# An audio tower: every attention computes its scores once and turns the probabilities, with mask on VectorE and maxima subtracted on GpSimd

**Trace summary.** One profiled execution on the slowest core, in us unless ns is written; L12 is line 12 of the kernel. 1 busy time (PEld: TensorE's weight loads), 2 busy tenths in 40 slices (PEclk: granted clock), 3 DMA queues, 4 the chain that ended last, 5 costly groups with the idle time before them and its releaser, 6 DMA issues. The chain is left out here.

```text
span 4168.4 us, 70285 instructions
## 1 busy us (share of the span) xinstructions
PE 3288.1 (79%) x23447; PEld 2211.3 (53%) x23448; DVE 2096.3 (50%) x4123; ACT 1232.3 (30%) x2459; POOL 1201.5 (29%) x935
## 2 busy tenths in 40 slices
PE   7589981658997599999813999578888777669999
PEld 3357761325775367777612998234333333255777
DVE  0444437313444335555452433578888888731443
ACT  2222110001211122222221443265555555413222
POOL 0102110101211123343255222056556555510221
PEclk9698875777888899999756999688898889769999
DMA  1000000671000200000152111311122222100000
GB/s 46 12 1 0 0 2 10 83 90 14 0 0 11 90 1 0 0 0 0 36 147 57 49 49 42 107 52 53 52 52 58 54 52 52 27 19 0 9 10 11
DMA packets 239716, 140.29 MB, mean 34 GB/s; under 512 B 169073, under 2 KB 212275, under 8 KB 239616
## 3 DMA queue, kind: packets, MB, share of 16 engines
q1 hardware_dynamic: 225952, 120.84, 12.7%
q0 software_dynamic: 12192, 14.43, 1.2%
q10 hardware_dynamic: 1472, 3.85, 0.3%
HBM read 103.54 MB, written 35.44 MB: 33 GB/s over the span
## 5 line engine op out<-in xcount | busy, mean ns | idle before, releaser
L2436 DVE TENSOR_TENSOR_SCAN ssm_state<-ssm_dA,ssm_dBx 128x372 f32<-128x372 f32 x512 | 434.6, 911 | 103.2 <-ACT ssm_dA L2225 82.4
L2131 POOL TENSOR_TENSOR ssm_dBx<-ssm_du,ssm_bc_wide 128x1488 f32<-128x1488 f32 x128 | 426.8, 3339 | 196.7 <-DVE ssm_state L2436 195.3
L2310 PE MATMUL ssm_y<-ssm_hC,top_ident 128*128 128x512 f32 (+1 forms) x768 | 406.9, 673 | 96.5 <-DVE ssm_hC L2441 89.2
L2225 ACT ACTIVATE ssm_dA<-ssm_delta,ssm_decay 128x368 f32<-128x368 f32 x512 | 276.9, 564 | 191.8 <-DVE ssm_state L2436 180.4
L2310 PEld LDWEIGHTS ssm_y<-ssm_hC,top_ident 128*128 128x128 f32 x768 | 157.8, 216 | 312.7 <-issue 163.6
L2441 DVE TENSOR_TENSOR ssm_hC<-ssm_state,ssm_c_wide 128x1488 f32<-128x1488 f32 x128 | 218.1, 1704 | 5.2
L643 ACT ACTIVATE dattn_probs<-dattn_scoresT 93x372 f32<-93x372 f32 x256 | 108.1, 472 | 357.3 <-PE dattn_scoresT L556 357.3
L570 PE MATMUL dattn_outputs<-dattn_v,dattn_probs 93*93 (+1 forms) x2048 | 187.9, 234 | 0.0
L570 PEld LDWEIGHTS dattn_outputs<-dattn_v,dattn_probs 93*93 93x93 f32 x2048 | 184.5, 165 | 3.6
L489 POOL TENSOR_TENSOR rattn_q<-rattn_q_all,rattn_only 128x372 f32<-128x372 f32 x64 | 51.7, 807 | 456.6 <-PE rattn_scoresT L556 246.5
L1409 POOL TENSOR_TENSOR dattn_square<-dattn_square,top_minus_half 93x16 f32<-93x16 f32 x32 | 92.7, 2896 | 281.9 <-DVEq L1485 281.9
(11 more groups left out here) (552 smaller groups left out, 7224.9 us busy)
## 6 DMA issues: line engine op xcount, KB each, us to landing
ssm_bc_wide<-bc_rows SPq DMA_DIRECT2D x128, 372.0 KB, 4.2
route_stage<-in_L_ffn_W SPq DMA_DIRECT2D x32, 512.0 KB, 4.4
qkv_rows<-rattn_rows SPq DMA_DIRECT2D x32, 288.0 KB, 3.1
rattn_heads<-qkv_rows SPq DMA_DIRECT2D x96, 96.0 KB, 4.9
moe_sent<-top_blank SPq DMA_DIRECT2D x1, 8060.0 KB, 27.2
tiles_x_in<-moe_sent SPq DMA_DIRECT2D x31, 260.0 KB, 2.6
ssm_state<-moe_back SPq DMA_DIRECT2D x32, 160.0 KB
tok_frames<-in_frames ACTq DMA_DIRECT2D x8, 376.0 KB, 8.7
```

The costliest lines, as they stand in the source:

```text
L2131: pool.tensor_tensor(dBx[:, k % 2, :, :], du[:, :, :], bc_wide[:, q % BUFS, 0, k % 2, :].unsqueeze(1).broadcast_to([P, CC, GT]), ALU.mult) ...
L2225: act.activation(by_utterance(dA[:, ring(k, c), 0:GT])[:, :, 1:], by_utterance(delta[:, c, :])[:, :, 1:], ACT.Exp, scale=decay[:, c, k:k + ...
L2310: mm = pe.matmul(ps_y[:, at], ident[:, :], hC[:, k % 2, :, :].rearrange("p c t -> p (c t)")[:, at], start=(k == 0), stop=(k == N - 1), ski ...
L2436: dve.tensor_tensor_scan(state[:, k % 2, c, :], dA[:, ring(k, c), 0:GT], dBx[:, k % 2, c, :], 0.0, ALU.mult, ALU.add).then_inc(scanned, 1)
```

**Timings so far.**

| stretch (us) | stage | PE | DVE | ACT | POOL | clock | L570 records |
|---|---|---|---|---|---|---|---|
| 500 to 550 | gattn, 16 maps | 49.16 | 20.66 | 9.74 | 9.70 | 0.86 | 160 |
| 1100 to 1150 | rattn, 16 maps | 49.16 | 21.46 | 10.07 | 10.12 | 0.89 | 160 |
| 1700 to 1750 | dattn, 32 maps | 49.77 | 29.92 | 11.57 | 18.99 | 1.00 | 192 |
| 4000 to 4050 | eattn, 16 maps, no mask | 48.76 | 20.94 | 12.23 | 10.11 | 1.00 | 176 |

**Task.**

```
att = einsum('bhtd,bhsd->bhts', q, k) * scale
att = where(tril(ones((T, T))), att, -inf)      # not in the experts' attention
att = softmax(att, axis=-1)
y = einsum('bhts,bhsd->bhtd', att, v)
return merge_heads(y) @ Wproj + bproj
```

**Modification.** The products for the transposed scores, for the mask, and for the subtraction of the maxima are gone, and so is the turning of the maxima. The selection of one map in a group of channels moves from the queries to the keys, so that one product with 372 columns gives the scores of four maps at once. With a mask, VectorE reads the two units of a pair from PSUM, adds the mask and writes them to SBUF, then takes the row maxima from there; GpSimd subtracts the maxima; ScalarE takes the exponential in place. Without a mask (eattn) VectorE takes the maxima and subtracts them, both from PSUM. TensorE then transposes the probabilities map by map into PSUM, and ScalarE copies them to SBUF as the stationary operand of the product with the values, which stays as it was. The probabilities of the next utterance are made while the current one is turned and weighed. The diff is cut to the buffers, the mask, and the work of the five engines:

```diff
...
-        self.negmax = s.sb("negmax", [P, maps])
-
-        self.split = s.sb("split", [P, self.parts, 2 * HEADS], BF16)
-        self.maxT = s.sb("maxT", [P, self.parts, T], BF16)
-        self.probs = s.sb("probs", [P, 4, GT])
+        self.negmax = s.sb("negmax", [P, 2, self.pairs, 8])
+        self.soft = s.sb("soft", [P, 2, self.pairs, 2, GT])
+        self.probs = s.sb("probs", [P, 2, 2, GT])
...
+    if a.causal:
+        pool.memset(a.mask[:, :], 0.0).then_inc(a.const_ready, 1)
+        pool.wait_ge(a.const_ready, 2)
+        mask = a.mask[:, :].rearrange("p (j t) -> p j t", j=4)
+        pool.affine_select(out=mask, in_=mask, compare_op=ALU.is_ge, fill=MASKED, base=0, pattern=[[0, 4], [-1, T]],
                            channel_multiplier=1).then_inc(a.const_ready, 1)
-        pool.wait_ge(a.const_ready, 5 + part)
...
     def cut(b, buf, c):
 
-        pool.wait_ge(a.scoredT, a.units * b + (c + 1) * a.units // DC)
-        pool.tensor_tensor(a.q[:, buf, c, :, :],
-                           a.q_all[:, c, bass.ds(b * T, T)].unsqueeze(1).broadcast_to([P, a.variants, T]),
+        if not isinstance(b, int) or b >= 2:
+            pool.wait_ge(a.scored, a.units * (b - 2) + (c + 1) * a.units // DC)
+        pool.tensor_tensor(a.k[:, buf, c, :, :],
+                           a.k_all[:, c, bass.ds(b * T, T)].unsqueeze(1).broadcast_to([P, a.variants, T]),
                            a.only[:, :].unsqueeze(2).broadcast_to([P, a.variants, T]), ALU.mult)
-        pool.tensor_copy(a.k[:, buf, c, :], a.k_all[:, c, bass.ds(b * T, T)]).then_inc(a.cut_ready, 1)
-
-    def step(b, buf):
-        cut(b + 1, 1 - buf, 1)
-        if root is not None:
-            root(b - 1)
-        cut(b + 2, buf, 0)
-
-    cut(0, 0, 0)
-    cut(0, 0, 1)
-    cut(1, 1, 0)
-    cut(1, 1, 1)
-    cut(2, 0, 0)
+        pool.tensor_copy(a.q[:, buf, c, :], a.q_all[:, c, bass.ds(b * T, T)]).then_inc(a.cut_ready, 1)
+
+    def shift(b, buf, p):
+
+        if a.causal:
+            rows = a.soft[0:T, buf, p, :, :].rearrange("p h (j t) -> p (h j) t", j=4)
+            pool.wait_ge(a.maxed, a.pairs * b + (p + 1))
+            pool.tensor_tensor(rows, rows, a.negmax[0:T, buf, p, :].unsqueeze(2).broadcast_to([T, 8, T]),
+                               ALU.add).then_inc(a.shifted, 1)
+
+    def utterance(b, buf, first, cutting):
+        for p in range(a.pairs):
+            shift(b + 1, 1 - buf, p)
+            if p == 1 and root is not None and not first:
+                root(b - 1)
+            if cutting and p % (a.pairs // DC) == 0:
+                cut(b + 2, buf, p * DC // a.pairs)
+
+    for b in range(2):
+        for c in range(DC):
+            cut(b, b, c)
+            if b == 0 and c:
+                for p in range(a.pairs):
+                    shift(0, 0, p)
+    utterance(0, 0, True, True)
     with pool.Fori(0, B // 2 - 2) as i:
         for j in range(2):
-            step(2 * i + j + 1, 1 - j)
-    step(B - 3, 1)
-    cut(B - 1, 1, 1)
+            utterance(2 * i + j + 1, 1 - j, False, True)
+    utterance(B - 3, 1, False, True)
+    utterance(B - 2, 0, False, False)
     if root is not None:
-        for b in (B - 3, B - 2, B - 1):
-            root(b)
-
-
-def attention_pe(pe, a, ident, ident16, w_out, before_out=None, extra_out=None):
...
     def scores(b, buf, p):
-        if 2 * p % (a.units // DC) == 0:
-            pe.wait_ge(a.cut_ready, DC * b + (2 * p * DC // a.units + 1))
-        pe.wait_ge(a.maxed, b * a.units + (2 * p + 2))
-        if a.causal:
-            for half in range(2):
-                pe.matmul(a.ps_s[0:T, half, 0:GT], ident16[:, 0:T], a.mask_q[:, :, :], start=True, stop=False,
-                          skip_group_check=True)
-        for j in range(4):
-            for half in range(2):
-                c, _, v = a.place(2 * p + half)
-                rows = slice(half * P // 2, (half + 1) * P // 2)
-                mm = pe.matmul(a.ps_s[0:T, half, j * T:(j + 1) * T], a.q[rows, buf, c, v + j, :], a.k[rows, buf, c, :],
-                               start=not a.causal, stop=True, skip_group_check=True)
-                if j == 3:
-                    mm.then_inc(a.scored, 1)
-
-    def turn_max(b, first):
-        pe.wait_ge(a.split_ready, b + 1)
-        if not first:
-            pe.wait_ge(a.added, b - 1)
-        for part in range(a.parts):
-            mm = pe.transpose(a.ps_g[0:2 * HEADS, 0, :].bitcast(BF16)[:, part * P:part * P + T], a.split[0:T, part, :],
-                              ident16[0:T, 0:T])
-        mm.then_inc(a.max_turned, 1)
-
-    def scores_t(b, buf, p):
-        pe.wait_ge(a.probs_ready, b * a.units + (2 * p + 2))
+        if p % (a.pairs // DC) == 0:
+            pe.wait_ge(a.cut_ready, DC * b + (p * DC // a.pairs + 1))
+        pe.wait_ge(a.evacuated, a.pairs * b + (p + 1))
         for half in range(2):
             c, _, v = a.place(2 * p + half)
             rows = slice(half * P // 2, (half + 1) * P // 2)
-            pe.matmul(a.ps_t[0:T, half, 0:GT], a.k[rows, buf, c, :], a.q[rows, buf, c, v:v + 4, :], start=True,
-                      stop=False, skip_group_check=True)
-        if p == 0:
-            pe.wait_ge(a.maxT_ready, b + 1)
+            pe.matmul(a.ps_s[0:T, half, 0:GT], a.q[rows, buf, c, :], a.k[rows, buf, c, v:v + 4, :], start=True,
+                      stop=True, skip_group_check=True).then_inc(a.scored, 1)
+
+    def turn_probs(b, buf, p):
+        pe.wait_ge(a.exp_ready, a.pairs * b + (p + 1))
+        pe.wait_ge(a.probs_ready, a.pairs * b + (p + 1))
         for half in range(2):
             for j in range(4):
-                part, row = divmod(a.first_map(2 * p + half) + j, HEADS)
-                mm = pe.matmul(a.ps_t[0:T, half, j * T:(j + 1) * T], a.sel[:, row, :], a.maxT[:, part, :],
-                               start=False, stop=True, skip_group_check=True)
-            mm.then_inc(a.scoredT, 1)
-
-    def weigh(b, buf, w):
-        if w == 0:
+                mm = pe.transpose(a.ps_t[0:T, half, j * T:(j + 1) * T], a.soft[0:T, buf, p, half, j * T:(j + 1) * T],
+                                  ident[0:T, 0:T])
+        mm.then_inc(a.probs_turned, 1)
+
+    def weigh(b, buf, p):
+        if p == 0:
             pe.wait_ge(a.outputs_read, b + 1)
-        pe.wait_ge(a.probs_ready, b * a.units + (w + 3))
-        for j in range(4):
-            m = a.first_map(w) + j
-            if a.banks_o == 1:
-                h, bank = m, buf
-            else:
-                h, bank = m // 2, m % 2
-            mm = pe.matmul(a.ps_o[0:T, bank, h * (HD + 1):(h + 1) * (HD + 1)], a.probs[0:T, w % 4, j * T:(j + 1) * T],
-                           a.v[0:T, b, h, :], start=True, stop=True, skip_group_check=True)
+        pe.wait_ge(a.probs_ready, a.pairs * b + (p + 2))
+        for half in range(2):
+            for j in range(4):
+                m = a.first_map(2 * p + half) + j
+                if a.banks_o == 1:
+                    h, bank = m, buf
+                else:
+                    h, bank = m // 2, m % 2
+                mm = pe.matmul(a.ps_o[0:T, bank, h * (HD + 1):(h + 1) * (HD + 1)], a.probs[0:T, p % 2, half, j * T:(j + 1) * T],
+                               a.v[0:T, b, h, :], start=True, stop=True, skip_group_check=True)
         mm.then_inc(a.weighed, 1)
 
     def turn_ctx(b, buf, first):
...
     def utterance(b, buf, first, last, second=False):
-        pairs = a.units // 2
-        for p in range(pairs):
+        for p in range(a.pairs):
             if not last:
                 scores(b + 1, 1 - buf, p)
-            if p == pairs - 1 and not first:
+            turn_probs(b, buf, p)
+            if p == a.pairs - 1 and not first:
                 turn_ctx(b - 1, 1 - buf, second)
-            scores_t(b, buf, p)
             if p:
-                weigh(b, buf, 2 * p - 2)
-                weigh(b, buf, 2 * p - 1)
-            if p == pairs - 1 and not first:
-                project(b - 1, second, False)
-        weigh(b, buf, a.units - 2)
-        weigh(b, buf, a.units - 1)
-        if not last:
-            turn_max(b + 1, False)
+                weigh(b, buf, p - 1)
+            elif not first:
+                weigh(b - 1, 1 - buf, a.pairs - 1)
+            if p == a.pairs - 1 and not first:
+                project(b - 1, second)
 
...
+    def exponential(b, buf, p):
+        act.wait_ge(a.shifted, a.pairs * b + (p + 1))
+        act.activation(a.soft[0:T, buf, p, :, :], a.soft[0:T, buf, p, :, :], ACT.Exp, scale=a.exp_scale).then_inc(a.exp_ready, 1)
+
+    def take_probs(b, p):
+        act.wait_ge(a.probs_turned, a.pairs * b + (p + 1))
+        act.wait_ge(a.weighed, a.pairs * b + (p + 1))
+        act.activation(a.probs[0:T, p % 2, :, :], a.ps_t[0:T, :, 0:GT], ACT.Copy).then_inc(a.probs_ready, 1)
 
...
     def utterance(b, buf, first, last):
-        for w in range(a.units):
-            n = b * a.units + w
-            act.wait_ge(a.scoredT, n + (2 * a.units + 1))
-            act.wait_ge(a.weighed, n + 1)
```

(147 more changed lines are left out.)

6 lines of the change are left out of this document (3 added, 3 removed).

**Predicted.** TensorE was taken to bound every attention loop. Gains of about 95 us (gattn, rattn), 5 us (eattn) and 20 us (dattn) sum to 120 us, giving 4060 us, range 3985 to 4145 us.

**After the run.** New time over old: 0.996, so close to no change.

The change takes the kernel from 4175.26 to 4155.24 us (medians of 16 executions each); the ratio is 0.996 with a 95% interval of 0.9947 to 0.9972. The profiled executions have spans of 4168.4 and 4152.7 us.

| stage | before (us) | after (us) | difference (us) |
|---|---|---|---|
| gattn | 317.9 | 225.9 | -92.0 |
| rattn | 320.5 | 229.7 | -90.8 |
| dattn | 528.6 | 723.9 | +195.3 |
| eattn | 288.5 | 263.6 | -24.9 |

What follows compares the result with a forecast made beforehand.

Steps and rivals of the forecast that it cites:

- TensorE sets the pace in every attention loop: All attention loops: TensorE is busy 48.8 to 49.8 of 50 us, while no other engine passes 30.
- The products removed outweigh the transposes by about 0.3 us a pair, and with the clock recovering in part an utterance of the 16-map attentions gains 1.5 us: gattn and rattn: TensorE saves about 0.3 us a pair, 1.5 us an utterance, over 64 utterances about 95 us.
- The experts' attention gains about 5 us: eattn: with no mask to lose, it gains perhaps 5 us.
- The differential attention gains about 20 us, at 15.5 to 16.5 us an utterance: dattn: 15.5 to 16.5 us an utterance instead of 16.7, as VectorE and GpSimd fill up; about 20 us over 32.
- VectorE and GpSimd block each other, as the strongest way to the other side: dattn: a 19 us chain per utterance, while the clock eats gattn's and rattn's gain; about 4250 us; chance of slower 0.10.

**Why the prediction was wrong.**

The main cause of the measured outcome: in the differential attention the new code makes TensorE wait for VectorE whenever its clock is up, five times by 2.1 us, behind a small product that takes up to 2.37 us beside GpSimd instead of 0.23, and three times by less. After each of these waits the clock falls to 1.2 GHz and stays there, for up to 133 us. Over the loop of that attention the clock averages 0.54 where it was 0.96. The waits themselves are only 13.2 us, but the loop grows from 529 to 724 us, and that takes back 195 of the 208 us that the other three attentions gain.

- *TensorE sets the pace in every attention loop.* Right, and after the change too: in the low stretches of the differential attention it is busy 130.00 of 130.00 us. Only in the short stretches at full clock does it wait for VectorE there. What the prediction did not ask is at which clock TensorE would set the pace.
- *The products removed outweigh the transposes by about 0.3 us a pair, and with the clock recovering in part an utterance of the 16-map attentions gains 1.5 us.* The direction was right, the term was mis-sized by half: it gained 3.0 us, from 10.0 to 6.97, and the gated attention and that of layer 1 gained 183 us, not 95. Eight transposes of 93 x 93 take 0.73 us, not the 1.25 us taken from two transposes of the context up to the next product's start. That start is not a measure of the transposes alone: ahead of the wide scores the pair took 0.31 us, ahead of the products with the values, after the change, 0.21 us. The removed products were put at 1.2 us a pair; their starts in the trace of before lie 1.25 us apart in the gated attention and 1.40 us in the differential one. And the clock, which the prediction counted only in part, went from 0.87 and 0.88 over 280 us of the loops to 1.00 in the stretches of 50 us shown after the change. In the trace of before it falls behind the turning of the maxima, where TensorE idles 0.37 us in one utterance (clock 0.59 from 514 to 516 us, 0.50 from 516 to 520 us), and that turning is gone. That this is why the clock rose was not tested by itself.
- *The experts' attention gains about 5 us.* It gained 25. The transposes, cheaper than counted by 0.5 us a pair, are enough for that (1.0 us in an utterance of two pairs, an estimate from the 1.25 and 0.73 us); no run tests it by itself.
- *The differential attention gains about 20 us, at 15.5 to 16.5 us an utterance.* This is the step that failed: it lost 195 us, at 22.6 us an utterance. The prediction saw that VectorE and GpSimd would fill up there and that VectorE's operations stretch beside GpSimd, but it took the clock for granted and so priced a wait at its own length. The waits came to 13.7 us in the whole loop; TensorE's busy time grew from 525.6 to 710.1 us, and that is the clock, as the next figure shows. Two terms behind it were mis-sized as well. TensorE's own work at full clock takes 12.7 us an utterance, as the run without the normalization shows (406 us in 32 utterances), not the 15.3 us that are left of 16.7 when the 1.4 us counted for four pairs are taken off; and VectorE was busy 14.2 us an utterance (453.9 us in the loop), not 12.5. So at full clock VectorE no longer fits behind TensorE. With the 2.1 us of waiting at their own length an utterance would take 14.8 us, an estimate, and still less than the 16.5 us of before.
- *VectorE and GpSimd block each other, as the strongest way to the other side.* Blocking came, but by its own length it is worth the 14.8 us just estimated and not 19 us; the 22.6 us came through the clock of this stage. The clock of the others rose.

What shows the cause. With the old code in the differential attention alone the kernel took 3953 us beside 4171 before, so the loss lies in that stage. With the normalization left out there, and TensorE's products the same, the stage took 447 us and the kernel 3884, and the clock was 0.99 over 300 us: the new mix of products can hold the clock. With a wait of 1.0 us in some of the utterances of the gated attention, 20.3 us of waits in all, that loop went from 226 to 341 us, at a clock of 0.69 in its middle: such a wait costs far more than itself. Folding the scaling by lambda away removed the one wait that the trace showed, and yet the kernel took 4148 us, since a wait of 1.05 us for a stretched VectorE operation then stood ahead of each fall of the clock, and one of 1.35 to 1.57 us behind it. When the difference of the maps was moved to PSUM as well, so that two VectorE operations took 0.42 us again instead of 1.53 and 1.69 beside GpSimd, the two waits shrank to 1.04 us together, the stage to 550 us and the kernel to 3985.

What these runs do not show is a rule for the clock. In the experts' attention waits of up to 0.35 us left it at 1.00 over 160 us, while one of 0.34 us ahead of them was followed by a fall. And in the run without the normalization it fell twice, for 17 and for 38 us, while TensorE was busy all the time and the trace shows no wait.

On the stretching, the Trainium skill, "SBUF — State Buffer", section "SBUF: two separate sides", says that VectorE operations with two SBUF inputs and GpSimd operations that read SBUF take turns on a shared pair of ports, each for a whole instruction. The trace agrees: 1.53 and 1.69 us with both inputs in SBUF, 0.42 us with one in PSUM and the same work on GpSimd.

On the clock, the Trainium skill, "TensorE: Matmul & The Clock Gate", section "A second HAM failure mode: psum-queue depth-cycling", tells of short idle times between groups of products that make the clock swing between its levels. The trace of the run with the difference in PSUM agrees, with 1.04 us of waiting in an utterance, after which the clock is low for some 7 us of every 17. The experts' attention, with its waits of up to 0.35 us, does not swing over 160 us.

What stays open: why the low level lasts so much longer in one case than in another, and that length is most of the price. After the change it lasted from 13 to 133 us at a time, with TensorE busy throughout; with the difference in PSUM some 7 us; with the subtraction moved to VectorE, and waits of 1.3 us in all in a raised stretch, some 55 us. Whether the new mix of products, with its transposes, has a part in how slowly the clock comes back is not tested. The subtraction moved off GpSimd brought in another wait and did not settle how much of the loss is the stretching alone.

**What to carry to other kernels.**

Where TensorE sets the pace, price a new wait on it by the clock as well as by its length: look in the trace for what follows TensorE's idle time, and work out the engines' chain for the upper clock level, since at the lower one the waits that came ahead of the fall are hidden. Here some 20 us of waits of about 1 us cost 115 us, while the waits of up to 0.35 us in the experts' attention left the clock at 1.00 over 160 us. In a stage where VectorE and GpSimd share the softmax, look for VectorE operations with both inputs in SBUF that stretch beside a GpSimd operation (here to 1.53 and 1.69 us against 1.45 us of the subtraction beside them), and put one of the inputs in PSUM where there is room. Judge each stage by itself: a result of 0.4% was here the sum of 208 us gained and 195 us lost.

**What the runs showed of the hardware.**

- TensorE stayed at 1.2 GHz for 130 us while the trace has it busy all the time (130.00 of 130.00 us). The same products ran at a clock of 0.99 for 300 us in the run without the normalization, and there too the clock was low for 17 and for 38 us with TensorE busy throughout. A busy TensorE and a low clock do not exclude each other.
- With waits of 0.39 and 0.65 us in an utterance of 17.1 us, 29 times in the loop, the clock fell after the second. With waits of 0.15 or 0.35 us, 16 in 160 us, it stayed at 1.00; behind one of 0.34 us ahead of them it fell.
- A small VectorE operation can be held up too: the product of 16 columns with minus lambda, one tensor and one scalar a row from SBUF, took 0.23 us in every utterance before the change and up to 2.37 us beside GpSimd after it.
- A transpose of 93 x 93 f32 took 0.09 us within a row of eight (0.73 us), against 0.155 us for one in a pair of 93 x 128 ahead of another kind of product.
